# Ten source tiles of a graph layer fetched row by row by the sync engine

**Trace summary.** How to read it: one execution, slowest core, us unless ns; L and a number is a source line. 1 busy time by engine, 2 the same in 40 slices (tenths; PEclk the granted TensorE clock), 3 DMA queues, 4 the chain that set the end, 5 groups by cost and what they waited for, 6 DMA issues and landing times.

```text
span 1266.5 us, 16375 instructions
## 1 busy us (share of the span) xinstructions
PE 762.5 (60%) x3665; PEld 515.7 (41%) x3665; DVE 1030.2 (81%) x3336; ACT 866.7 (68%) x2192; POOL 953.5 (75%) x995
## 2 busy tenths in 40 slices
PE   3875000021123333333059999999999999999980
PEld 1442000010012222222036767666767766776760
DVE  6998999999999999999956666667666667666671
ACT  3797888878878877788875555655555665555561
POOL 7777777777777777777777777777777777777775
PEclk9897555555566666666669999999999999999995
DMA  8576999999999999999943333333433443333321
GB/s 292 176 280 239 354 416 410 387 403 379 383 393 377 384 361 365 367 354 342 338 143 96 103 109 113 113 116 117 117 117 118 120 122 120 119 119 118 109 94 68
DMA packets 87513, 292.91 MB, mean 231 GB/s; under 512 B 29265, under 2 KB 43962, under 8 KB 62584
## 3 DMA queue, kind: packets, MB, share of 16 engines
q1 hardware_dynamic: 32072, 116.46, 26.2%
q10 hardware_dynamic: 14368, 102.81, 19.5%
q0 software_dynamic: 40976, 72.60, 18.9%
HBM read 168.19 MB, written 128.72 MB: 234 GB/s over the span
## 4 chain that ended last, share of the span: by engine, by line
DVE 45%; PE 40%; DMA 5%; issue 3%; ACT 3%; POOL 3%; ACTq 0%; SPq 0%; POOLq 0%; DVEq 0%
PE ps L951 22%; DVE bst L764 16%; DVE xy L707 16%; PE ps L923 7%; PE ps L912 6%; DMA out_dram<-xd,six 4%; DVE oh_lo L685 3%; PE ps L936 3%; ACT xy L478 2%; PE ps L945 2%; POOL out_dram L427 2%; DVE oh_hi L683 1%; DVE var L754 1%; POOL xs L397 1%; DVE rstd L773 1%
## 5 line engine op out<-in xcount | busy, mean ns | idle before, releaser
L416 POOL DMA_INDIRECT look<-degree_root_table,tix x394 | 372.3, 945 | 120.1 <-issue 120.1
L478 ACT ACTIVATE xy<-xy,nmr,rstd 128x256 f32<-128x256 f32 (+1 forms) x783 | 404.3, 587 | 35.2 <-DVE nmr L728 25.3
L951 PE MATMUL ps<-w_sb,ab 128*128 128x256 f32 x1584 | 392.6, 404 | 0.0
L912 PE MATMUL ps<-xs,match 128*1 128x256 f32 x394 | 123.8, 397 | 415.8 <-ACT xs L537 262.3
L951 PEld LDWEIGHTS ps<-w_sb,ab 128*128 128x128 f32 x1584 | 310.1, 201 | 67.2 <-issue 24.6
L764 DVE BATCH_NORM_STATS2 bst<-xy 128x6 f32<-128x256 f32 (+1 forms) x783 | 282.8, 402 | 0.0
L427 POOL DMA_INDIRECT out_dram<-xd,six x197 | 197.8, 1004 | 60.1 <-issue 51.9
L397 POOL DMA_INDIRECT xs<-in_x_dram,rix x197 | 193.9, 984 | 60.5 <-issue 57.3
L707 DVE TENSOR_TENSOR xy<-xy,ps 128x2048 f32<-128x2048 f32 x98 | 222.5, 2270 | 0.0
L408 POOL DMA_INDIRECT xd<-in_x_dram,rix x182 | 173.3, 952 | 55.5 <-issue 55.5
L912 PEld LDWEIGHTS ps<-xs,match 128*1 128x1 f32 x394 | 17.3, 81 | 468.2 <-issue 467.5
(11 more groups left out here) (84 smaller groups left out, 923.8 us busy)
## 6 DMA issues: line engine op xcount, KB each, us to landing
xy<-in_x_dram SPq DMA_DIRECT2D x97, 1024.0 KB, 9.3
out_dram<-xy ACTq DMA_DIRECT2D x97, 1024.0 KB, 9.0
kr<-edge_keys SPq DMA_DIRECT2D x99, 128.0 KB, 3.1
look<-degree_root_table,tix POOLq DMA_INDIRECT x394, 6.2
xs<-in_x_dram,rix POOLq DMA_INDIRECT x197, 3.0
out_dram<-xd,six POOLq DMA_INDIRECT x197, 2.4
xd<-in_x_dram,rix POOLq DMA_INDIRECT x182, 3.2
xy<-in_x_dram SPq DMA_DIRECT2D x1, 672.0 KB, 8.3
```

The costliest lines, as they stand in the source:

```text
L416: nc.gpsimd.indirect_dma_start(look[:, t, k:k + 1], None, table, bass.IndirectOffsetOnAxis(ap=tix[:, t, k:k + 1], axis=0)).then_inc(s_look ...
L478: ins = nc.scalar.activation(xy[0:pc, slot, r, :], xy[0:pc, slot, r, :], ACT.Identity, scale=rstd[0:pc, slot, r:r + 1], bias=nmr[0:pc, slo ...
L912: nc.tensor.matmul(ps_c, match[:, t // 2 % NM, t % 2, 0:1], xs[:, t % KX, :], start=True, stop=True).then_inc(s_csum, 1)
L951: last = nc.tensor.matmul(acc, ab[:, q % NA, m, h, k, :], w_sb[:, m, k, :], start=False, stop=(h == 1 and m == 1 and k == KB - 1))
```

**Timings so far.**

| what | value |
|---|---|
| time, median of three (lowest to highest) | 1270.57 us (1269.39 to 1272.21) |
| profiled execution: its time, its span | 1268.3 us, 1266.5 us |
| busy: PE, DVE, ACT, POOL | 60%, 81%, 68%, 75% |
| indirect transfers issued by POOL, and the time between two | 994, about 0.30 us |
| source gather (L397): mean of one, idle before 197 of them | 984 ns, 60.5 us |
| dense load (L307) and dense store (L494): median from issue to landing | 9.3 us, 9.0 us |
| issue of the last dense store | 646.47 us |
| start of TensorE's last products (L951, 16 matmuls in 3.72 us) | 1225.46 us |
| start of the last scatter | 1255.20 us |
| sync engine: waits for a dense store (L307), for a match (L313) | 528.2 us, 537.0 us |
| issue of one key load (L313), median | 320 ns |

**Reference program.**

```python
def _L0_gnn_ref(feat, W1, W2, b, src, dst):       # feat 100000 x 256, 25000 edges, dst sorted
    out_deg = jnp.maximum(segment_sum(ones, src), 1.0)
    in_cnt = segment_sum(ones, dst)
    t1 = feat @ W1
    msg = t1[src] + feat[src] * feat[dst] @ W2
    msg = msg / (sqrt(out_deg[src]) * sqrt(out_deg[dst]))[:, None]
    agg = segment_sum(msg, dst)
    embed = jnp.where(in_cnt[:, None] > 0, t1 + agg, 0) + b
    embed = leaky_relu(embed, 0.01)
    return embed / jnp.maximum(norm(embed, axis=1), 1e-12)

x = _layernorm(x + _L0_gnn_ref(x, W1, W2, b, src, dst))
```

**Modification.** Ten source tiles (28, 30, 32, 34 and 58, 84, 110, 136, 162, 188) are no longer gathered by GpSimd. For each of their 127 rows the sync engine reads the source number from DRAM into a register, 16 numbers to a group, and issues a transfer of the one row at that address, without a check of its bounds. It does 8 rows after each dense step's load from step 12 on, and 10 rows after each pair's key load, one tile at a time. These tiles have two semaphores of their own.

```diff
+    ROWS_DENSE = [2 * p for p in (14, 15, 16, 17)]
+    ROWS_PAIRS = [2 * p for p in range(29, 98, 13)]
+    BY_ROW = ROWS_DENSE + ROWS_PAIRS
+    FETCH_FROM, PER_DENSE, PER_PAIR, GROUP = 12, 8, 10, 16
...
         def sources_in(t):
 
-            return s_xsin[t % 8], 16 * (min(t, USED - 1 - (USED - 1 - t) % 8) // 8 + 1)
+            if t in BY_ROW:
+                i = BY_ROW.index(t)
+                return s_xsrow[i % 2], 16 * TE * (i // 2 + 1)
+            return s_xsin[t % 8], 16 * gathers_to(t)
...
+            def fetch_rows(n, tiles):
+
+                done = P * BY_ROW.index(tiles[0])
+                for k in range(fetched[0], min(fetched[0] + n, done + P * len(tiles))):
+                    i, e = k // P, k % P
+                    t = BY_ROW[i]
+                    if e == 0:
+                        if i >= 2:
+                            sp.wait_ge(s_xsrow[i % 2], 16 * TE * (i // 2))
+                        if t // 2 >= XP:
+                            sp.wait_ge(s_sums, t // 2 - XP + 1)
+                        fetched[0] = k + 1
+                        continue
+                    if not rows:
+
+                        first = t * TE - 1 + e
+                        size = min(GROUP, P - e, 1024 - first % 1024)
+                        _, values = nc.values_load_multi_w_load_instructions(
+                            src[first:first + size].rearrange("(o e) -> o e", o=1), engines=[mybir.EngineType.SP],
+                            min_val=0, max_val=N - 1,
+                            skip_runtime_bounds_check_because="every source is a node of the graph, 0 to N - 1")
+                        rows.extend(values)
+                    sp.dma_start(xs[e:e + 1, t % KX, :], x[bass.ds(rows.pop(0), 1), :]).then_inc(s_xsrow[i % 2], 16)
+                    fetched[0] = k + 1
+
             def dense_step(c):
                 if is_chunk(c + AHEAD):
                     load(c + AHEAD)
+                if c >= FETCH_FROM:
+                    fetch_rows(PER_DENSE, ROWS_DENSE)
 
             def pair_step(q):
                 if is_pair(q + NK):
                     load_keys(q + NK)
+                if fetched[0] < P * len(BY_ROW):
+                    t = BY_ROW[fetched[0] // P]
+                    if t in ROWS_PAIRS and (fetched[0] % P > 0 or q >= t // 2 - XP + 3):
+                        fetch_rows(PER_PAIR, [t])
...
                 for t in (2 * p, 2 * p + 1):
-                    if t >= 8:
-                        pool.wait_ge(s_xsin[t % 8], 16 * (t // 8))
+                    if t in BY_ROW:
+                        continue
+                    if gathers_to(t - 8) > 0:
+                        pool.wait_ge(s_xsin[t % 8], 16 * gathers_to(t - 8))
```

**Outcome.** The kernel now needs 19.4% more time.

The time went from 1271.39 us (median of four runs of the kernel before, taken with it) to 1518.08 us (1510.04 to 1522.89): ratio 1.1936, 95% interval 1.1882 to 1.1990. The profiled execution has a span of 1508.3 us against 1266.5.

What follows compares the result with a forecast made beforehand. It took GpSimd's back-to-back order of work as the bound. Ten gathers fewer save 12.8 us (5.0 before the first scatter, 7.7 in the pairs): 1270.6 - 12.8 = 1257.8, with a little lost at the stores 1259 us, range 1254 to 1300.

Steps and rivals of the forecast that it cites:

- The cost of a row on the sync engine: Sync engine, dense steps and pairs: a row costs 0.45 to 0.6 us, and may cost 0.62 us in either.
- The route to slower that it named: Sync engine: rows of 0.70 us deliver loads and keys late, time near 1345 us; slower by over 0.2% had chance 0.32.
- GpSimd sets the end of the kernel before: Whole span: GpSimd's order of work bounds the kernel, its indirect transfers issued back to back to the last scatter.
- a gather is worth 1.28 us: GpSimd: each gather removed saves about 0.98 us plus 0.30 us of issue; ten save 12.8 us.
- The sum of 7.7 us for these six: Pairs: six gathers fewer save 7.7 us, as GpSimd is slower there than TensorE's 6.54 us a pair.
- TensorE's slack: End of the pairs: TensorE has some 16 us to spare against GpSimd, its last product ending about 1229.
- The four tiles in the dense steps: Ahead of the first scatter: four gathers fewer save 5.0 us, bringing it from 660.9 to 655.9, nearly all kept.

**Why the prediction was wrong.**

**The cost of a row on the sync engine: this step failed.** The prediction took 0.45 to 0.6 us for fetching one row, with reading its source number into a register and working out its address, and found room for 0.62 us in either stage. The issue with its address did cost only 0.41 us at the median. What was mis-sized is the reading of the source numbers, for which no row of the kernel before had a price. For each group of 16 numbers it is two reads, one behind the other, during which the sync engine does nothing else: a pointer, 1.1 to 1.2 us in the pairs and a median of 2.7 in the dense stage, and the numbers, 1.7 us at best where the group begins at a multiple of 16 bytes and about 6 us or more elsewhere. Summed over the trace of the change, the 80 groups took 497 us, 0.39 us for each of the 1,270 rows on top of its issue. In a slow tile of the dense stage 16 rows with their reads and two chunk loads took 18.2 us, 9.1 us for a step that used to take 5.28, and VectorE, with 166.9 us of waits for loads that it did not have before, ran at that pace.

**The main cause of the measured 247 us** is these blocking reads on top of the row issues, in the same instruction stream that has to issue the chunk loads and the keys. With the numbers read only once and all 1,270 rows still issued, the kernel took 1290.91 us instead of 1518.08: 227 us went with the reads. With the reads but one row transfer in sixteen, and all gathers back on GpSimd, it took 1305.77 us. Each by itself nearly fits into the sync engine's free time; the sum does not. Much of the reads' length was where a group begins: with each group after a tile's first cut at a multiple of four numbers (16 bytes), the change took 1362.5 us (one run).

**The route to slower that it named was the right one, at too small a size.** It had the sync engine deliver loads and keys late, with a row of 0.70 us, and came to 1345 us. With the reads a row came to about 0.8 us on average (0.41 and 0.39) and to 1.1 in the slow tiles of the dense stage, and the time lay beyond the range, whose upper end of 1300 did not even reach the rival it named. A cost without a row deserved a wider range.

**GpSimd sets the end of the kernel before, and a gather is worth 1.28 us: shown, for six of the ten.** With only the six tiles of the pairs fetched by row and the groups cut at 16 bytes, GpSimd issued back to back, its last scatter started 7.75 us earlier than before the change, and the kernel took 1260.65 us against 1269.07. The sum of 7.7 us for these six was right, under the condition that the sync engine keeps up; only that one of the six gathers lies ahead of the first scatter, and not in the pairs.

**TensorE's slack was 9.4 us and not 16: a second step that was off.** The prediction let GpSimd's 12.8 us come through because TensorE had some 16 us to spare. In the kernel before, the last scatter started 29.7 us after TensorE's last products. In the kernel after and in all four experiments it started 20.3 to 20.4 us after them, so only 9.4 us were free. With TensorE's products where they were, ten gathers fewer could not have brought the time below about 1261 us (an estimate: 1270.6 - 9.4). The six gathers alone used nearly all of that.

**The four tiles in the dense steps were to bring 5.0 us, and they did not.** Even with the numbers read once, the dense loads landed 15.2 us after their issue instead of 9.3, and the first scatter came 23 us later, not 5 us earlier. That small transfers between the big ones might delay the loads had no place in the prediction; the cause of the delay is not shown. Behind that late start the gathers taken out of the pairs brought nothing either (594.2 us from first to last scatter, as before): TensorE, which began its pairs 33 us later and took the same 568.0 us for them, then set the end.

**What to carry to other kernels.**

An engine that the profile shows as idle is not free: when work is given to it, price every instruction of its stream, the reads into registers first, and hold the sum against the step in which its next load or key is due. Here the reads alone cost 37 us and the rows alone 22, but both together, beyond the step, 247. Where numbers must be read into registers, begin each group at a multiple of 16 bytes; that one line was worth 156 us here. And measure the slack of the engine that comes next before counting on a gain: it was 9.4 us here, less than the 12.8 us that were to be saved.

**What the runs showed of the hardware.**

- A read of 16 four-byte numbers into the sync engine's registers took 1.7 us at best at a 16-byte boundary and about 6 to 6.9 us off it, in the pairs: 0.11 us or about 0.40 us a number. The last group of a quick tile has only 15 numbers and took longer than 16, 2.53 us in tile 84; the shortest read, in the run with groups cut at 16 bytes, took 0.47 us, and it was of a single number. Pieces of four numbers at a boundary and single numbers otherwise, about 0.42 us each, would give 1.7 us (four pieces), 2.5 us (three pieces and three single numbers) and 6.7 us (sixteen); that it goes in pieces is inferred from these times, not shown.
- The Trainium skill, "Runtime: NRT & Kernel Launch", section "Instruction fetch mechanics", gives about 200 ns for a register of such a load, even in bulk; the trace has half of that in one case and double in the other, and here the measurement decides.
- The pointer read ahead of each group took 1.1 us beside the pairs' transfers and a median of 2.7 us (up to 4.3) in the dense stage, where the DMA engines were 0.77 busy (100 to 820 us), against 0.39 in the pairs (900 to 1200 us).
- A row issue with a register's address took 0.41 us from start to start, and 0.32 us where 16 registers were used over and over; there the trace has an instruction that works out an address 16 times instead of 1,270.
- With eight transfers of 1 KB between two loads of 1 MB, and no reads between, the loads' median landing was 15.2 us against 9.3 in the kernel before, though the added bytes are under 1%. In the change itself, where the loads come further apart, it was 7.0 us. The cause of this was not separated.
